# One stage of a decoder layer: order of the loads, banks, and who copies the filter chunks

### Which function is being tuned?

```python
q = silu(dwconv(hs @ Wq, conv_q)); k = silu(dwconv(hs @ Wk, conv_k)); v = silu(dwconv(hs @ Wv, conv_v))
beta = sigmoid(hs @ Wb)
# delta rule, per chunk of 32 tokens (q and k normalized, kb = beta * k):
attn = where(strict, -(kb @ k.T), 0);  T = inv(eye(32) - attn);  u = T @ (beta * v);  w = T @ kb
...
paths = stack([dwconv(v, fir_s), dwconv(v, fir_m), dwconv(v, fir_l), delta_path, v])   # 3, 15 and 64 taps
stats_flat = concat of mean, mean square, mean absolute value and norm of each path
logits = gelu(concat([hs, stats_flat]) @ gW1 + gb1) @ gW2 + gb2
```

### What was edited?

- In SP's queue each turn of the loop begins with `load_x(n)`; then `store_qk(n - 2)`, and then `store_decays(n - 4)` in place of `n - 3`. Behind the loop one more `store_decays` stands after the first filter load.
- POOL issues the gate rows over other turns: rows 1 to 7 in turns 0, 1, 2, 2, 3, 4, 5 instead of 0, 1, 1, 2, 2, 3, 4, and the sums move from turns 5 and 6 to turns 6 and 7.
- The last group of grams (block 7, group 1) goes to banks 4 and 5 instead of 6 and 7, and waits for those banks' readers instead of the scaling of the group before it.
- The chunks use the halves of PSUM as `half_of` says: chunks 0 and 1 both the first half, then second, first, second and so on. `filters(1)` follows the last grams at once.
- `SHARED_CHUNKS` is 0, 1, 14, 15 instead of 0, 1, 2, 3, 4, 15. DVE copies its part of chunks 0 and 1 before the solver and of 14 and 15 after it.
- `load_toep` is a function of the stage that takes the engine; every call gives SP, as before.

```diff
@@ -329,7 +329,21 @@
 
             return 2 * ((PAIRS * n + TURN[p]) % 2) + m
 
-        SHARED_CHUNKS = {0, 1, 2, 3, 4, NFC - 1}
+        SHARED_CHUNKS = {0, 1, NFC - 2, NFC - 1}
+
+        def load_toep(eng, n):
+
+            for w in range(2):
+                eng.wait_ge(half_done[w], n)
+                eng.dma_start(toep[0:REACH, w, :, :].rearrange("p c n -> p (c n)"), M.fir_dram[2 * n + w]).then_inc(toep_in[w], 16)
+
+        def half_of(n):
+
+            return 0 if n == 0 else (n + 1) % 2
+
+        def gram_bank(n, g):
+
+            return V_BANK if n == NBLK - 1 and g == 1 else G_BANK
 
         def pieces(n, by_dve):
 
@@ -338,7 +352,7 @@
 
         def pieces_until(n, by_dve):
 
-            return sum(len(pieces(m, by_dve)) for m in range(n % 2, n, 2))
+            return sum(len(pieces(m, by_dve)) for m in range(n) if half_of(m) == half_of(n))
 
         def wait_for_readers(eng, n):
 
@@ -362,7 +376,7 @@
         def piece(n, q, f):
 
             out = M.filtered[q * QUART:(q + 1) * QUART, f, n, :, :]
-            return out, fir_psum[f * QUART:(f + 1) * QUART, n % 2, :, q * B:(q + 1) * B].rearrange("p c b -> p b c")
+            return out, fir_psum[f * QUART:(f + 1) * QUART, half_of(n), :, q * B:(q + 1) * B].rearrange("p c b -> p b c")
 
         @block.sync
         def _(sp):
@@ -392,11 +406,6 @@
                 sp.dma_start(M.ndg_dram[here].rearrange("b t n -> t b n"),
                              ndG[:, u, :, :, :].rearrange("t b h c -> t b (h c)")).then_inc(nd_stored[u], 16)
 
-            def load_toep(n):
-                for w in range(2):
-                    sp.wait_ge(half_done[w], n)
-                    sp.dma_start(toep[0:REACH, w, :, :].rearrange("p c n -> p (c n)"), M.fir_dram[2 * n + w]).then_inc(toep_in[w], 16)
-
             def load_window(n):
                 sp.wait_ge(half_done[1], max(n - 1, 0))
                 for q in range(NQ):
@@ -412,14 +421,15 @@
             sp.dma_start(wb[:, :, :], M.wb_dram.rearrange("(k p) n -> p k n", p=128)).then_inc(weights_in, 16)
             last = NBLK - 1
             for n in range(NBLK):
+                load_x(n)
                 if n >= 2:
                     store_qk(n - 2)
-                load_x(n)
-                if n >= 3:
-                    store_decays(n - 3)
+                if n >= 4:
+                    store_decays(n - 4)
             sp.wait_ge(blank, 2)
-            load_toep(0)
+            load_toep(sp, 0)
             store_qk(last - 1)
+            store_decays(last - 3)
             store_decays(last - 2)
             for g in range(2):
                 sp.wait_ge(v_kept[g], NBLK)
@@ -427,7 +437,7 @@
             load_window(1)
             store_qk(last)
             store_decays(last - 1)
-            load_toep(1)
+            load_toep(sp, 1)
             load_window(2)
 
             sp.wait_ge(gate_step, 5)
@@ -437,15 +447,15 @@
                 sp.wait_ge(nd_stored[u], 16 * (NC + 1) * ((NBLK - u) // 2))
             sp.dma_start(nd[0:held, :, :, :], blocks[0:held]).then_inc(nd_in, 16)
             store_decays(last)
-            load_toep(2)
+            load_toep(sp, 2)
             load_window(3)
             for u in range(2):
                 sp.wait_ge(nd_stored[u], 16 * (NC + 1) * (NBLK // 2))
             sp.dma_start(nd[held:128, :, :, :], blocks[held:128]).then_inc(nd_in, 16)
-            for n in range(3, NFC):
-                load_toep(n)
-                if n + 1 < NFC:
-                    load_window(n + 1)
+            for n in range(4, NFC):
+                load_toep(sp, n - 1)
+                load_window(n)
+            load_toep(sp, NFC - 1)
             for g in range(2):
                 sp.wait_ge(inv_row[g], CB - 1)
             sp.dma_start(M.inv_dram.rearrange("b h (c i) j -> (b h) c i j", i=CB), inv[:, :, :, :]).then_inc(inv_stored, 16)
@@ -509,13 +519,19 @@
                 def step(n):
                     pe.wait_ge(silu_done[1], n + 1)
 
-                    pe.wait_ge(gram_scaled[1 - g], n + g)
+                    if n == NBLK - 1 and g == 1:
+                        pe.wait_ge(tanh_done, NBLK)
+                        pe.wait_ge(ssq_kept, NBLK)
+                        for half in range(2):
+                            pe.wait_ge(v_kept[half], NBLK)
+                    else:
+                        pe.wait_ge(gram_scaled[1 - g], n + g)
                     for q in (2 * g, 2 * g + 1):
                         for h in range(H):
                             rows = slice((h % 2) * DV, (h % 2) * DV + DV)
                             at = (2 * (q % 2) + h // 2) * L
                             kT = qkv[rows, n % 2, KD + h // 2, q * L:q * L + L]
-                            mm = pe.matmul(psum[:, G_BANK + h % 2, at:at + L], kT, kT, start=True, stop=True)
+                            mm = pe.matmul(psum[:, gram_bank(n, g) + h % 2, at:at + L], kT, kT, start=True, stop=True)
                     mm.then_inc(gram_mm[g], 1)
                 return step
 
@@ -525,12 +541,12 @@
                 u = n % 2
                 pe.wait_ge(window_in[u], 16 * NQ * (n // 2 + 1))
 
-                pe.wait_ge(kept_act[u], pieces_until(n, False))
-                pe.wait_ge(kept_dve[u], pieces_until(n, True))
+                pe.wait_ge(kept_act[half_of(n)], pieces_until(n, False))
+                pe.wait_ge(kept_dve[half_of(n)], pieces_until(n, True))
                 for w in range(2):
                     pe.wait_ge(toep_in[w], 16 * (n + 1))
                     for c in range(TC):
-                        mm = pe.matmul(fir_psum[:, u, TC * w + c, :], toep[:, w, c, :],
+                        mm = pe.matmul(fir_psum[:, half_of(n), TC * w + c, :], toep[:, w, c, :],
                                        window[:, u, :, TC * w + c, :], start=True, stop=True)
                     mm.then_inc(half_done[w], 1)
 
@@ -563,12 +579,10 @@
             filters(0)
             grams(0)(last)
             grams(1)(last)
-            pe.wait_ge(tanh_done, NBLK)
-            pe.wait_ge(ssq_kept, NBLK)
+            filters(1)
             for g in range(2):
-                pe.wait_ge(v_kept[g], NBLK)
                 pe.wait_ge(gram_scaled[g], NBLK)
-            for n in range(1, NFC):
+            for n in range(2, NFC):
                 filters(n)
 
         @block.scalar
@@ -651,7 +665,7 @@
                     act.wait_ge(half_done[w], n + 1)
                 for q, f in pieces(n, False):
                     out, kept = piece(n, q, f)
-                    act.activation(out, kept, ACT.Copy).then_inc(kept_act[n % 2], 1)
+                    act.activation(out, kept, ACT.Copy).then_inc(kept_act[half_of(n)], 1)
 
         @block.vector
         def _(dve):
@@ -729,7 +743,7 @@
                     for q in (2 * g, 2 * g + 1):
                         at = (q % 2) * 2 * L
                         ins = dve.tensor_tensor(ndG[:, u, q, :, :].rearrange("p (a b) t -> p b a t", b=2),
-                                                psum[:, G_BANK:G_BANK + 2, at:at + 2 * L].rearrange("p b (a t) -> p b a t", t=L),
+                                                psum[:, gram_bank(n, g):gram_bank(n, g) + 2, at:at + 2 * L].rearrange("p b (a t) -> p b a t", t=L),
                                                 wide(neg_decay[:, u, q, :].rearrange("p (a b) -> p b a", b=2), [128, 2, 2, L], 3),
                                                 ALU.mult)
                     ins.then_inc(gram_scaled[g], 1)
@@ -742,7 +756,7 @@
                         dve.wait_ge(half_done[w], n + 1)
                     for q, f in pieces(n, True):
                         out, kept = piece(n, q, f)
-                        dve.tensor_copy(out, kept).then_inc(kept_dve[n % 2], 1)
+                        dve.tensor_copy(out, kept).then_inc(kept_dve[half_of(n)], 1)
 
             last = NBLK - 1
             for n in range(NBLK):
@@ -768,8 +782,7 @@
             decays(last)
             scale_grams(0)(last)
             scale_grams(1)(last)
-            for n in range(1, 5):
-                keep_pieces(n)
+            keep_pieces(1)
 
             def solution_rows(i, part):
 
@@ -797,7 +810,7 @@
                     dve.wait_ge(inv_mul[part], i)
                     dve.tensor_reduce(row, p, AX.X, ALU.add).then_inc(inv_row[part], 1)
 
-            for n in range(5, NFC):
+            for n in range(2, NFC):
                 keep_pieces(n)
 
         @block.gpsimd
@@ -839,16 +852,16 @@
             for n in range(NBLK):
                 if n >= 1:
                     inverse_norms(n - 1)
-                if n in (1, 2):
-                    gate_rows(2 * n)
+                if n == 2:
+                    gate_rows(3)
                 square(0)(n)
                 square(1)(n)
-                if n <= 4:
-                    gate_rows((1, 3, 5, 6, 7)[n])
-                if n == 5:
+                if n <= 5:
+                    gate_rows((1, 2, 4, 5, 6, 7)[n])
+                if n == 6:
```

(2 more changed lines are left out.)

### What does the profiler show before the change?

How to read it: one execution, slowest core, us unless ns; L and a number is a source line. 1 busy time by engine, 2 the same in 40 slices (tenths; PEclk the granted TensorE clock), 3 DMA queues, 4 the chain that set the end, 5 groups by cost and what they waited for, 6 DMA issues and landing times. The chain is left out here.

```text
span 1593.6 us, 24831 instructions
## 1 busy us (share of the span) xinstructions
PE 1360.5 (85%) x8188; PEld 1038.0 (65%) x8189; DVE 927.1 (58%) x1747; ACT 683.7 (43%) x1241; POOL 542.7 (34%) x460
## 2 busy tenths in 40 slices
PE   4867756739999999659999999988979999999995
PEld 1433446738888888548888888874756666666643
DVE  4878838978999999725445444536512121212196
ACT  2534427947777777513334433332012222222214
POOL 2545510013555555513222212211324444444311
PEclk9988979779999999869999999978989999999998
DMA  3796497653333333023221211014011111111164
GB/s 88 178 230 179 140 242 215 179 156 100 94 94 92 92 92 96 23 90 101 84 87 58 78 60 60 22 58 135 1 66 54 59 55 57 55 54 58 61 194 132
DMA packets 147325, 158.20 MB, mean 99 GB/s; under 512 B 63440, under 2 KB 112176, under 8 KB 145712
## 3 DMA queue, kind: packets, MB, share of 16 engines
q1 hardware_dynamic: 134320, 123.63, 26.8%
q0 software_dynamic: 8320, 29.37, 7.1%
q10 hardware_dynamic: 4608, 4.20, 0.8%
HBM read 104.72 MB, written 42.99 MB: 93 GB/s over the span
## 5 line engine op out<-in xcount | busy, mean ns | idle before, releaser
L2518 DVE TENSOR_TENSOR hidden<-unit_psum,gate 128x352 f32<-128x352 f32 x72 | 37.8, 525 | 210.2 <-ACT gate L2481 210.2
L1931 POOL TENSOR_TENSOR scores<-scores,score_max 128x1024 f32<-128x1024 f32 x32 | 60.8, 1900 | 241.5 <-DVE score_max L1859 241.5
L468 PE MATMUL proj_psum<-filtered 128*128 128x512 f32 x192 | 98.6, 662 | 47.6 <-DMA filtered<-in_xT 43.0
L2449 PE MATMUL unit_psum<-wd,hiddenT 128*128 (+1 forms) x432 | 111.9, 395 | 14.2 <-issue 13.1
L683 DVE SCALAR_TENSOR_TENSOR filtered<-proj_psum,conv_taps,filtered 128x508 f32<-128x508 f32 (+1 forms) x144 | 95.0, 734 | 31.5 <-ACT filtered L582 31.5
L2380 POOL DMA_INDIRECT unit_rows<-x_rows,token_of_slot x72 | 70.1, 974 | 126.8 <-PE unit_psum L2423 104.3
L533 PE MATMUL proj_psum<-window,toep 128*128 128x128 f32 x512 | 78.5, 323 | 40.3 <-DMA toep<-in_fir 22.2
L654 ACT ACTIVATE filtered<-proj_psum 32x512 f32<-32x512 f32 x156 | 91.7, 588 | 39.9 <-PE proj_psum L533 36.3
L2387 POOL DMA_INDIRECT outs<-unit_out,choice_of_slot x72 | 71.3, 990 | 99.5 <-DVE unit_out L2523 96.9
L533 PEld LDWEIGHTS proj_psum<-window,toep 128*128 128x128 f32 x512 | 74.8, 235 | 43.9 <-issue 35.9
L2449 PEld LDWEIGHTS unit_psum<-wd,hiddenT 128*128 128x128 f32 (+1 forms) x432 | 76.4, 190 | 36.9 <-issue 29.2
(11 more groups left out here) (286 smaller groups left out, 3287.7 us busy)
## 6 DMA issues: line engine op xcount, KB each, us to landing
toep<-in_fir SPq DMA_DIRECT2D x32, 384.0 KB, 4.0
neg_decay_blocks<-in_gw1s POOLq DMA_DIRECT2D x8, 1280.0 KB, 11.6
ndg<-filtered SPq DMA_DIRECT2D x8, 1024.0 KB, 5.7
neg_decay_gram<-ndg SPq DMA_DIRECT2D x16, 512.0 KB, 3.7
ctxT_tiles<-in_ctxT SPq DMA_DIRECT2D x16, 512.0 KB, 3.6
gathered<-outs SPq DMA_DIRECT2D x32, 256.0 KB, 3.0
window<-value SPq DMA_DIRECT2D x32, 192.0 KB, 3.9
filtered<-in_xT SPq DMA_DIRECT2D x8, 512.0 KB, 5.0
```

What stands on the lines that cost most here:

```text
L468: mm = pe.matmul(psum[:, pair_bank(n, p, m % 2), :], wqkv[m // KD][:, k, (m % KD) * 128:(m % KD) * 128 + 128], xT[:, u, k, :], start=(k == ...
L1931: pool.tensor_tensor(sc[:, i % 2, t, :, :], sc[:, i % 2, t, :, :], wide(mx[:, t, :], [128, XH, L], 2), ALU.subtract).then_inc(shifted[t], 1)
L2449: mm = pe.matmul(psum[:, u, DOWN, 0:D], hidT[0:HR[t], u, t, :], M.wd[0:HR[t], bass.ds(chosen["down"], 1), t, :].rearrange("p e n -> p (e n)"),
L2518: dve.tensor_tensor(hid[:, u, :], psum[:, u, UP, 0:EH], gate[:, u, :], ALU.mult).then_inc(hid_done[u], 1)
```

### What were the times without the change?

| | |
|---|---|
| median of 3 runs | 1591.66 us (1590.24 to 1593.5) |
| the profiled execution | 1595.26 us, span 1593.6 us |
| granted clock of TensorE, mean | 0.929 |
| busy: PE, DVE, ACT, POOL | 1360.5, 927.1, 683.7, 542.7 us |
| the changed stage | from about 17 to 342 us of the span |

### Did it help?

The edit saved 1.3% of the run time.

The changed kernel takes 1572.72 us (median of 4 runs, 1569.91 to 1573.64), the kernel before beside it 1592.58 (4 runs, 1590.24 to 1594.14): ratio 0.9874, 95% interval 0.9855 to 0.9892. The profiled run of the changed kernel took 1569.91, span 1568.2.

A forecast was written before the change was run, and what follows sets the result against it. No engine was taken as full: PE and DVE wait for late x, and the stage ends with solver plus store. 14 us in the loop and 5.5 behind it, 19.5, give 1572.2 us, range 1564 to 1584.

The forecast's parts named there:

- the likeliest case: Whole kernel: all terms hold, 1572.2 us, own range 1567 to 1579, chance 0.5.
- The loop: Loop over eight blocks: 14 us less; bounds 5 if half returns for want of bandwidth, 18 at best.
- x first: SP's loop queue: x ahead of stores arrives on time, ending DVE's idle 9.69 and 3.36 us, 13.0 together.
- The sum is 0: Gate sums a block later: DVE's stall moves, not removed; block 5 gains 4.4, block 6 loses 2.3, block 7 2.1.
- the 1 above: Loop, block 2: about 1 us gained from x on time, including gate-row pressure on x falling a little early.
- In block 2 about 1: Loop, block 2: PE's 3.02 us wait for x costs DVE little, so about 1 us is gained.
- Rival 1: Loop: the DMA engines are the bound, half of the 14 lost and 1 more, 11.5 in all, 1580 us; chance 0.2.
- Behind the loop: Filter chunks and solver: earlier solver, ACT setting the end, 5.5 us less; bounds 3 to 8, nothing if ACT isn't fed.
- The 1 us of the banks: End of loop to chunk 2: other banks save about 2 us on PE and DVE, 1 us let through.
- Rival 2: Filter half: chunks don't end earlier, the 5.5 us vanish and the loop's 14 remain, 1577.7 us; chance 0.15.
- Rival 3: Loop: scaling grams newly waits for later gram stores, slower, 1600 us with waits of 7 each; chance 0.09.
- Filter loads by SP, 0: Filter loads: already on SP, the helper only moved out, so 0 us.

The follow-up runs named there:

- only_order: The kernel before with only SP's loop queue in the new order (x first, gram stores a block later): 1583.81 us, ratio 0.9962 to the kernel before.
- u_order: The changed kernel with SP's old loop order, x behind the q and k stores and grams of block n-3 stored in turn n: 1590.87 us, ratio 1.0016.
- decays_early: The changed kernel with the gram stores a block earlier, as before, but still behind x: 1574.57 us, ratio 0.9913 to the kernel before.
- u_gate: The changed kernel with the old turns for the gate rows and their sums: 1577.65 us, ratio 0.9928 to the kernel before.
- no_gate: The changed kernel without rows 1 to 7 of the gate's weight sum and their loads, POOL's sums kept: 1565.36 us, ratio 0.9851.
- gate_late_again: The changed kernel with gate rows 1 to 7 a block later and all sums in turn 7, second timing: 1566.31 us, ratio 0.9844 to the kernel before.
- u_shared: The changed kernel with the old SHARED_CHUNKS, DVE copying its parts of chunks 1 to 4 before the solver: 1576.1 us, ratio 0.9923.
- run 11: Not a label but a count: the kernel before, unchanged, was run 11 times on one chip, 1582.84 to 1594.54 us.

### Why was the prediction right, and where it was not?

**Total and sign.** 1572.2 predicted, 1572.72 measured. The profiled span fell by 25.4, the medians by 19.9: before's profiled run lay 2.7 above its median, after's 2.8 below its own. That the total came out so close is luck in part: two of its terms were mis-sized in opposite directions, as the next two paragraphs say. The range of the likeliest case, 1567 to 1579, isn't what its own bounds add up to either: gains of 5 + 3 to 18 + 8 give 1566 to 1584.

**The loop.** Predicted 14, measured 14.5 and 11.4 in two profiles. DVE's last loop instruction ends at 178.5, predicted near 180; blocks 4 and 6 wait below 2 us for x. The sum was right; the shares in it were not. "x first" was to bring the whole 14, with the gate turns at 0, and alone it brought 8.6 of the loop and 6 us of the time (only_order). The mechanism, x behind the stores, is shown by u_order and decays_early. For block 6 the stores ahead did not delay the issue: PE's small rows of block 4 ended at 133.13, and SP issued x at 133.18. What was late there is the flight, 15.4 us until PE started.

**Gate rows: the step that failed.** The prediction said "The sum is 0". Its bookkeeping of the DVE stall was right: 4.58 us in block 6, 2.27 in block 7, each beside a sum on POOL. What it mis-sized is what the rows' turns do to x. It put a small gain "in the 1 above" and a loss in a bound; with x first the turns are worth 2 to 5 us of the loop and about 8 of the time (u_gate against changed). It also misread the edit: turn 1 loses a row, but turn 2 keeps two. And it did not see that with the old turns POOL's wait for a row, ahead of block 2's squares, can hold up PE and the next x (4.27 us in only_order, 1.21 in u_gate). How the 8 us divide between this and x sharing the DMA engines with the rows stays open; u_gate's longer waits for x speak for the sharing. A stalled instruction's "like" does not always take 0.16 to 0.17 either: the last section shows one of 4.71.

**"In block 2 about 1".** The wait grew from 3.02 to 4.02. The row that POOL issues at 44.24 is in flight when SP issues x at 47.15 (POOL's and SP's timelines after):

```profile
44.24 1.06 POOL L838 DMA_DIRECT2D neg_decay_blocks<-in_gw1s  x1
47.15 0.37 SPq L388 DMA_DIRECT2D filtered<-in_xT  x1
```

Take the row away (no_gate) or issue it at 59.83 (gate_late_again), and the wait is gone.

**Rival 1** was half right. Gate rows do hold up x: waits of 4.02 and 1.99 remain with x first in SP's queue, and none without the rows. The Trainium skill (DMA: Bandwidth & Descriptors, Issuing engines are not separate DMA queues) says that whichever engine issues a transfer, all share the same 16 engines and interleave. The trace agrees. But half of the loop's 14 was not lost: the loop fell by 11.4 to 14.5. What the rows still cost, 3 to 8 us of the loop (no_gate), was left to gain beyond the forecast.

**Behind the loop.** Predicted 5.5, with 1 us from the banks within it; measured 6.1 to 7.9 against before's profile, 3.9 to 5.7 against only_order's, which has the same copies as before. The predicted mechanism is shown by u_shared: the copies before the solver had set its start. ACT sets the end now: it copies without a gap from 219.92 to 315.24, and PE's last filters wait for it. The solver started at 220.26 (predicted "about 220") and the next stage at 318.99 (near 322). The 1 us of the banks was not shown. Rival 2 did not come: ACT's chunk 2 begins 33.9 us after the first filters, against 36.4 before.

**Rival 3** did not come: no scaling of the grams waits for a store in the changed kernel (DVE's one wait there, 2.3 us, is for PE), and decays_early, which gives those stores their old turn, is no faster.

**Filter loads by SP, 0:** nothing moved that could be tried apart.

### What carries over to other kernels?

When a queue is written out by hand, put what an engine will wait for ahead of what nobody waits for, and then look at the queues of the other issuers: a load first in its own queue still shares the DMA engines with theirs, and a DMA that waits in an engine's queue holds up that engine's work behind it. Price such edits one by one and together. Where a serial solver waits behind copies that another engine has time for, move the copies behind the solver, until the other engine's run of copies is what ends the stage, and then share that. Before crediting an edit with a few us of a stage, profile the same kernel more than once.

### What was unexpected of the hardware?

- A load of x of 512 KB, 5.0 us at the median before, was issued at 47.15 beside a gate row issued at 44.24, and PE could start on it only at 56.27, 9 us later. With no row beside it (gate_late_again) x was issued at 46.85, and PE used it at 51.79 without waiting.
- Issuing the stores holds SP itself. SP's queue of the changed kernel, the stores of one block's grams and the next load of x:

```profile
125.42 4.32 SPq L404 DMA_DIRECT2D nd<-filtered  x4
129.78 1.67 SPq L406 DMA_DIRECT2D ndg<-filtered  x1
...
139.21 0.39 SPq L388 DMA_DIRECT2D filtered<-in_xT  x1
```

  Issuing four of 64 KB takes 4.32 us here (1.91 to 10.02 in this kernel's loop and just behind it) and one of 1024 KB 1.67, against 0.39 for the load of x. In the kernel before, x right behind stores took 1.24 and 1.58 to issue.
- The DVE stall beside POOL's sums also hits an instruction with one tile as its input: 2.20 us for the TENSOR_SCALAR of 128x16 in gate_late_again, 0.17 for the same in the changed kernel. The sums are not the only case: beside POOL's squares, instructions of 128x16 on DVE take 1.2 to 4.7 us in most blocks (DVE's and POOL's timelines before):

```profile
79.77 4.71 DVE L713 TENSOR_TENSOR beta_r<-tanh_beta,qk_ssq 128x16 f32<-128x16 f32 x1
80.34 4.10 POOL L811 TENSOR_TENSOR filtered<-filtered 128x1024 f32<-128x1024 f32 x2
```

- The kernel before, run 11 times on one chip, spread from 1582.84 to 1594.54 us, 0.7%.
